# Far cells on one queue: a graph layer whose unmultiplied adjacency cells are loaded by SyncE alone

### What is the reference?

```python
h = jnp.maximum(_layernorm(x, axis=-1), 0.0)
A_hat = adj + jnp.eye(adj.shape[0])
d_inv_sqrt = jnp.sum(A_hat, axis=1) ** (-0.5)
A_norm = d_inv_sqrt[:, None] * A_hat * d_inv_sqrt[None, :]
out = x + jax.nn.relu(A_norm @ (h @ W.T))
```

### What does the change do?

The transfers of far pieces are issued by SyncE alone, each over all four column quarters of a row quarter. ScalarE still waits for the slot and counts the piece, but issues nothing for it. A far piece now adds 16 per transfer to its slot's semaphore for n transfers, not 2n. Near, left and again pieces are loaded as before.

```diff
-        landed.append(16 * sum(2 * landing[k][3] if landing[k][0] == "far" else B for k in earlier + [m]))
+        landed.append(16 * sum(landing[k][3] if landing[k][0] == "far" else B for k in earlier + [m]))
...
-        def load_far(queue, quarters, m):
+        def load_far(m):
+
             kind, u, bb, n, v, cells = landing[m]
             to = far_block(m).rearrange("p a (b j) -> p a b j", b=B)
-            b0 = quarters[0]
             for a in range(n):
-                queue.dma_start(to[:, a, b0:b0 + 2, :],
-                                adj_far[u, :, bb + a, b0:b0 + 2, v * CELL:(v + cells) * CELL]
-                                ).then_inc(ld_slot[slot_of[m]], 16)
+                nc.sync.dma_start(to[:, a, :, :], adj_far[u, :, bb + a, :, v * CELL:(v + cells) * CELL]
+                                  ).then_inc(ld_slot[slot_of[m]], 16)
...
             if landing[m][0] == "far":
-                load_far(queue, quarters, m)
+                if queue is nc.sync:
+                    load_far(m)
             else:
                 load_cells(queue, quarters, m)
```

### What does the profiler show before the change?

The page is one execution under the profiler, slowest core; times in us unless marked ns, Lnnn a source line. Parts: engine busy times, 40 slices in busy tenths (PEclk is TensorE's granted clock), DMA queues, the critical chain, the costliest instruction groups (busy, mean ns, idle before and its releaser), DMA issues.

```text
span 1183.4 us, 9349 instructions
## 1 busy us (share of the span) xinstructions
PE 949.1 (80%) x2363; PEld 434.0 (37%) x2363; DVE 838.8 (71%) x1081; ACT 553.6 (47%) x1655; POOL 128.8 (11%) x102
## 2 busy tenths in 40 slices
PE   1713053483768879899998999999999999899997
PEld 1511021131323334344443444444444444344443
DVE  7952043373656867788887888888888888787785
ACT  0766675667655755462735626226246272100011
POOL 4021020110210101010101010000010000010011
PEclk9966576786979899999999999999999999999999
DMA  9999999999899999999999999999999799999993
GB/s 336 370 400 344 364 389 335 320 319 359 300 365 366 339 350 347 306 367 343 328 332 336 337 316 368 342 270 314 309 264 287 205 330 287 281 274 322 337 337 94
DMA packets 260486, 381.33 MB, mean 322 GB/s; under 512 B 10449, under 2 KB 237905, under 8 KB 260433
## 3 DMA queue, kind: packets, MB, share of 16 engines
q1 hardware_dynamic: 130288, 190.40, 51.3%
q10 hardware_dynamic: 130144, 190.34, 50.6%
HBM read 376.50 MB, written 4.19 MB: 322 GB/s over the span
## 4 chain that ended last, share of the span: by engine, by line
PE 43%; ACT 3%; DMA 3%; ACTq 1%; DVE 1%; SPq 1%; issue 0%; POOLq 0%; POOL 0%; DVEq 0%
PE bank L508 42%; DMA slot<-in_adj_dram 3%; ACT junk L547 2%; ACTq L289 1%; ACTq L297 1%; DVE adjT L701 0%; PE pre L484 0%; ACT slot L537 0%; ACT kept_cell L565 0%; SPq L342 0%; SPq L335 0%; DVE kept_cell L787 0%; POOLq L190 0%; POOL kept_cell L439 0%; SPq L289 0%
## 5 line engine op out<-in xcount | busy, mean ns | idle before, releaser
L508 PE MATMUL bank<-adjT,support 128*128 128x512 f32 x2048 | 908.2, 605 | 177.8 <-DVE adjT L701 177.7
L508 PEld LDWEIGHTS bank<-adjT,support 128*128 128x128 f32 x2048 | 394.4, 194 | 669.6 <-issue 666.4
L701 DVE STREAM_TRANSPOSE adjT<-slot 128x1024 f32<-128x1024 f32 x430 | 526.5, 1237 | 108.6 <-PE bank L508 97.2
L547 ACT ACTIVATE junk<-slot 128x384 bf16<-128x384 f32 (+2 forms) x732 | 348.1, 477 | 256.6 <-issue 144.9
L537 ACT ACTIVATE slot<-slot 128x6144 f32<-128x6144 f32 (+11 forms) x56 | 166.4, 2971 | 158.8 <-issue 74.7
L685 DVE TENSOR_REDUCE part<-slot 128x4 f32<-128x1536 f32 (+2 forms) x61 | 95.2, 1562 | 133.1 <-DMA slot<-in_adj_dram 133.1
L547 ACT ACTIVATION_READ_ACCUMULATOR junk<-slot 128x1 f32 x732 | 136.5, 186 | 0.0
L701 DVE STREAM_TRANSPOSE adjT<-kept_cell 128x1024 f32<-128x1024 f32 x70 | 85.0, 1231 | 27.6 <-PE bank L508 27.6
L428 POOL COPY kept_cell<-slot 128x2048 f32<-128x2048 f32 x35 | 65.1, 1892 | 352.5 <-DVE adjT L701 352.5
L565 ACT ACTIVATE kept_cell<-kept_cell,dinv 128x128 f32<-128x128 f32 x64 | 20.2, 389 | 176.1 <-DVE adjT L701 86.7
L416 POOL TENSOR_TENSOR dinv<-total,power 128x4 f32<-128x4 f32 x16 | 16.1, 1007 | 477.5 <-DVE total L755 477.5
(11 more groups left out here) (53 smaller groups left out, 166.3 us busy)
## 6 DMA issues: line engine op xcount, KB each, us to landing
slot<-in_adj_dram ACTq DMA_DIRECT2D x134, 768.0 KB, 13.3
slot<-in_adj_dram SPq DMA_DIRECT2D x134, 768.0 KB, 14.5
slot<-in_adj_dram ACTq DMA_DIRECT2D x66, 512.0 KB, 11.7
slot<-in_adj_dram SPq DMA_DIRECT2D x66, 512.0 KB, 12.6
slot<-in_adj_dram ACTq DMA_DIRECT2D x8, 1536.0 KB, 20.6
slot<-in_adj_dram SPq DMA_DIRECT2D x8, 1536.0 KB, 21.2
slot<-in_adj_dram SPq DMA_DIRECT2D x4, 1408.0 KB, 14.3
slot<-in_adj_dram ACTq DMA_DIRECT2D x4, 1408.0 KB, 15.0
```

The lines of the kernel that those rows point to most:

```text
L508: ins = nc.tensor.matmul(bank[bank_of(g)][:], support[:, v * R + t, :], adjT[at % TURNS][:, r, :], start=(n == first_of[g] and t == 0), st ...
L547: nc.scalar.activation(junk[at % JUNKS][:, :n], cells[:, c, :], ACT.Copy, accum_out=part[u % 2][:, k, c:c + 1]).then_inc(junk_done, 1)
L701: nc.vector.transpose(adjT[at % TURNS][:].rearrange("p t (c i) -> p t c i", i=Q), half.rearrange("p c (t r) -> p t c r", r=Q)).then_inc(t_ ...
```

### How fast was the old version?

| | |
|---|---|
| time, median of 3 | 1192.61 us (1184.71 to 1192.8) |
| profiled execution | 1185.19 us, its span 1183.4 us |
| PE, DVE, ACT busy, share of the span | 80%, 71%, 47% |
| moved by DMA | 381.33 MB, mean 322 GB/s |
| SyncE's queue (q1) / ScalarE's (q10) | 190.40 MB, 51.3% / 190.34 MB, 50.6% (which is which is not shown) |
| chain that ended last | PE 43%, ACT 3%, DMA 3% of the span |

### What was expected?

The prediction took loading to bound the kernel where the change acts. 12 us saved on ScalarE's far issues less 9 us for late near halves left about 3 us faster: 1190 us, range 1163 to 1224.

### Faster or slower?

The kernel now needs 2.7% more time.

The changed kernel takes 1222.37 us (median of 4, 1221.25 to 1226.12) against 1192.61 us: 1.0272 times the time before, 95% interval 1.0223 to 1.032. It is 30 us slower. Its profiled execution took 1223.4 us, with a span of 1221.6 us.

A forecast was written before the change was run, and what follows sets the result against it.

The forecast's parts named there:

- The change moves no byte away and leaves the descriptors as long as they were. So the transfer time itself should stay.: Loads from 200 to 600 us: DMA share already 0.99 to 1.07 at about 340 GB/s, so transfer time should stay.
- One queue might not fill the engines with far cells: Where only far cells are wanted, one queue doesn't fill the 16 engines as two did; slower had chance 0.30.
- The near piece's SyncE half comes 4.6 us late in a few of eleven waits, at full rate: Near loads behind far pieces: 4.6 us late; two of eleven waits cost 9 us, five or six make 25 us.
- ScalarE saves 12 us of issues on the chain.: Far issues where ScalarE sets the pace: four in a row cost 6 us, two such stages give about 12 us.

### Why was the prediction wrong?

It forecast 1190 us, no change that counts, and the kernel became 30 us slower (1222.37 us, 1.0272 times). The main cause: the multiplied cells (those of near, left and again pieces) are loaded in two halves, SyncE's into partitions 0 to 63 and ScalarE's into 64 to 127; they move fast only while both halves are in flight, and with all far cells on SyncE's queue the two halves of a piece no longer move together. Measured with loads alone, these cells move at 368 GB/s with SyncE on a quarter (32 partitions) of the one half and ScalarE on a quarter of the other, and at 215 with SyncE alone. In the changed kernel a stretch with SyncE's half alone, from 58 to 64 us, ran at 194 GB/s; in the kernel before, with both halves moving from 54 to 58 us, it was 365. By 700 us the changed kernel had moved 9.9 MB less, 31 us at its rate there, of the 38 us between the two profiled executions.

Not all of the 9.9 MB is lone halves. Of the first 700 microseconds, taken one by one, 40 have nearly only packets of up to 1.5 KB with under 15% of their bytes on the lesser queue (18 before); in 61 both queues move such packets, over 35% on the lesser one, but at under 300 GB/s (43 before). Such even but slow spells follow far pieces in both kernels: 271 GB/s from 192 to 201 us after, 231 from 50 to 53 us before. What makes them, and how the loss divides, is not shown.

- **"The change moves no byte away and leaves the descriptors as long as they were. So the transfer time itself should stay."** This is the step that failed. It took equal bytes and equal runs for equal time. For far cells it holds, 420 GB/s from one queue and 417 from two; each of these transfers writes all 128 partitions (cut to 64 partitions and alone, far cells moved at 211). For the multiplied cells, which the change doesn't touch, it doesn't hold: their rate hangs on what moves beside them, 194 GB/s for a half alone and 365 for both. The DMA share couldn't show it, at 1.05 and 1.06 for 367 and 319 GB/s (40 to 120 us, before and after). With all of adj on SyncE's queue, in order, the kernel took 1611.19 us.
- **One queue might not fill the engines with far cells** (one of the two ways to slower that were named). Refuted: 418 GB/s on one queue and on two, with loads alone.
- **The near piece's SyncE half comes 4.6 us late in a few of eleven waits, at full rate** (1536 KB at 336 GB/s are 4.7 us). The place was right, the reason and size not. The near sums came 10.9 us late where they had begun at 104.69 us and 15.9 us late where they had begun at 284.32 us, and their waits grew by 35.8 us in all. A wrong order alone doesn't account for that: the late halves moved at about half the rate, and with all of adj on one queue, where no half overtakes another, the kernel was slowest of all.
- **ScalarE saves 12 us of issues on the chain.** Not seen. Its far sums were idle behind issues for 74.2 us, before 74.7. The four far issues near 600 us that had cost 6 us of ScalarE's time stayed on the chain as 12.4 us of SyncE's.
- **Merging or queue.** The change did two things: it merged two transfers into one, and it moved them to one queue. With the two old transfers per far piece kept, but both on SyncE, the kernel took 1219.61 us (1.0243 times): the queue is the cause. With the merged quarters shared out evenly to both queues at every piece it took 1202.18 us (1.0092), and 10 of the 12.4 us left are estimated from the far rate of 400 GB/s in place of 418, measured with runs half as long.

The Trainium skill, "SBUF — State Buffer", section "Door 1: The DMA port swizzle (why `[64,N]` ≈ `[32,N]`)", says that DMA bandwidth depends on how many of 16 SBUF ports the partitions of a transfer reach, that partitions 0 to 31 and 0 to 63 both reach the same 8 of them, and 64 to 127 the other 8, with about 218 GB/s for 8 ports. The measured 215 GB/s of cells on SyncE alone, 210 of two queues on one quarter and 211 of far cells into partitions 0 to 63 alone agree with it. By that map SyncE's quarters 0 and 1 lie on one half of the ports and ScalarE's on the other, so that either queue alone has half of them.

Left open: turning whole far pieces over to the queues in turn brought the time only to 1208.01 us (1.018, 1.0087 to 1.0272). In that run too a half moved nearly alone (212 GB/s from 50 to 53 us), but how much of the remaining loss is that and how much chance was not settled. Cutting far pieces by partitions (1240.78 us) and holding ScalarE's halves back (1304.53 us) disturbed other things, and their times settled nothing.

### What carries over to other kernels?

Before a transfer is moved from one queue to another, look at what the other queue's transfers run beside: those that write only partitions 0 to 63, or only 64 to 127, may owe their rate to a partner that writes the other half, and a lopsided queue parts them although none of their lines was touched. Read GB/s by stretch, not the busy share of the DMA engines, which was 1.06 at 368 GB/s and 1.10 at 215. Keep both queues level at every piece, so that the two sides of a paired load start and end together: that brought the time to 1202.18 us, where the same bytes in whole pieces by turns left it at 1208.01.

### What did the runs show of the hardware that was not expected?

- Two queues on the same 32 partitions are no faster than one: 210 GB/s against 215. With different columns of adj into the same partitions they reach 230, with columns of one quarter into partitions 0 to 31 beside 64 to 95 (and 32 to 63 beside 96 to 127) 369.
- 64 partitions are no faster than 32: far cells into partitions 0 to 63 alone moved at 211 GB/s, into 64 to 127 alone at 214.
- Transfers of 128 partitions fill the engines from one queue: 418 GB/s. The same far pieces cut in two halves of 64 partitions, one on each queue, moved at 300 GB/s (26 to 36 us), though together they write all partitions; the reason is not shown.
- Cells on one queue in parts of 8 partitions (192 KB each) moved at 65 GB/s, in transfers over 64 partitions (96 KB each) at 50, with DMA shares of 0.56 and 0.13: the engines were far from filled, and such small pieces can't stand in for a second queue.
